# Row-maximum slots: a key quarter of both heads in layer 0, both heads on one key tile in layer 1

## What was changed

In layer 0 the units that hold a slot stay the same, but a slot now holds one quarter of the keys for both heads of a pair (one matmul on each row half) in place of two quarters for one head; each matmul signals, VectorE waits for two signals, and it writes two maxima per slot into a wider `mx`. In layer 1 a slot is what it was, but the units are others: of 13 taus six now hold two slots, four hold one and three none; before three held two and ten held one.

```diff
-def rowmax_slots():
+def spread_slots():
+    units = [13 * m + o for m in range(8) for o in (0, 1, 3, 4, 6, 8, 9, 11)]
+    return {u: (k, k // 8, k // 4 % 2, k % 4) for k, u in enumerate(units)}
+
+def paired_slots():
     at, seen = {}, [0, 0]
-    units = [13 * m + o for m in range(8) for o in (0, 1, 3, 4, 6, 8, 9, 11)]
+    units = [26 * m + o for m in range(4) for o in (0, 1, 2, 4, 5, 8, 9, 11, 12, 13, 16, 17, 18, 20, 21, 25)]
     for k, u in enumerate(units):
         j = 1 - u % 2
...
+        slots = SPREAD if first else PAIRED
-        mx = sb("mx", [P, QT, 2, HP, 2], F32)
+        mx = sb("mx", [P, QT, 2, HP, 4 if first else 2], F32)
+        RM_FILLED = 2 if first else 1
...
             def rowmax_slot(u):
-                k, j, p, qt, half = ROWMAX[u]
-                at = 64 * j
+                k, *what = slots[u]
...
                 pe.wait_ge(rm_free, k + 1)
-                for c in range(2):
-                    o = (2 * half + c) * RMO
+                if first:
+                    p, qt, quarter = what
+                    banks = [(0, quarter), (1, quarter)]
+                else:
+                    j, p, qt, half = what
+                    banks = [(j, 2 * half), (j, 2 * half + 1)]
+                for c, (j, quarter) in enumerate(banks):
+                    rows, o = slice(64 * j, 64 * j + MAX_ROW), quarter * RMO
                     mm = nc.tensor.matmul(rowmax[k % 2][:, 512 * c:512 * c + RMW],
-                                          qx[at:at + MAX_ROW, nxt, p, qt * P:(qt + 1) * P],
-                                          kx[at:at + MAX_ROW, nxt, p, o:o + RMW], start=True, stop=True)
-                mm.then_inc(rm_filled, 1)
+                                          qx[rows, nxt, p, qt * P:(qt + 1) * P],
+                                          kx[rows, nxt, p, o:o + RMW], start=True, stop=True)
+                    if first:
+                        mm.then_inc(rm_filled, 1)
+                if not first:
+                    mm.then_inc(rm_filled, 1)
...
-                    dve.wait_ge(rm_filled, k + 1)
+                    dve.wait_ge(rm_filled, RM_FILLED * (k + 1))
                     src = rowmax[k % 2][:, :].rearrange("q (c k) -> q c k", c=2)[:, :, 0:RMW]
                     if first:
-                        nc.vector.tensor_reduce(mx[:, qt, j, p, half:half + 1], src, AX.XY, ALU.max)\
+                        p, qt, quarter = what
+                        nc.vector.tensor_reduce(mx[:, qt, :, p, quarter], src, AX.X, ALU.max)\
                             .then_inc(rm_free, 1)
```

More of the change, by code:

```diff
@@ L65, in rowmax_slots @@
     return at
-ROWMAX = rowmax_slots()
 HALF_K = NRM // 2
 HALF_TAU = TAUS // 2
-assert all((k < HALF_K) == (p < HP // 2) == (u < UNITS // 2) for u, (k, j, p, qt, half) in ROWMAX.items())
+SPREAD, PAIRED = spread_slots(), paired_slots()
+assert all((k < HALF_K) == (p < HP // 2) == (u < UNITS // 2) for u, (k, p, *_) in SPREAD.items())
+assert all((k < HALF_K) == (p < HP // 2) == (u < UNITS // 2) for u, (k, j, p, *_) in PAIRED.items())
 def width(t):
@@ L406, in pe_body @@
                     score_unit(2 * tau, bank_a)
-                if mx_on and 2 * tau in ROWMAX:
+                if mx_on and 2 * tau in slots:
                     rowmax_slot(2 * tau)
@@ L412, in pe_body @@
                     score_unit(2 * tau + 1, bank_b)
-                if mx_on and 2 * tau + 1 in ROWMAX:
+                if mx_on and 2 * tau + 1 in slots:
                     rowmax_slot(2 * tau + 1)
@@ L619, in dve_body @@
                         .then_inc(mx_a_ready, 1)
-                if mx_on and u in ROWMAX:
-                    k, j, p, qt, half = ROWMAX[u]
+                if mx_on and u in slots:
+                    k, *what = slots[u]
                     if k == 0 and not first:
@@ L656, in dve_body @@
                     .then_inc(mx_b_ready, 1)
-                dve.sem_inc(rm_filled, -NRM)
+                dve.sem_inc(rm_filled, -RM_FILLED * NRM)
                 if not first:
```

## The program it belongs to

```python
scores = einsum('nqhd,nkhd->nhqk', q, k)          # 16 heads, 256 queries, 1601 keys
scores = where(mask == 0, NEG_INF, scores)
attn = softmax(scores / sqrt(D_K), axis=-1)       # needs the maximum of each row
out = einsum('nhql,nlhd->nqhd', attn, v)
x = x + tanh(g) * (out @ Wo.T + bo)
```

## The kernel as it stood

| what | value |
|---|---|
| time, median of 3 | 3730.19 us (3727.57 to 3732.1) |
| profiled execution | 3698.14 us, its span 3696.3 us |
| mean granted TensorE clock | 0.934 |
| TensorE matmul busy | 3360.3 us (91%) |
| VectorE busy | 2352.5 us (64%) |
| ScalarE busy | 2276.8 us (62%) |
| 600 to 1300 us (layer 0) | PE 685.88, DVE 560.01, ACT 562.14 us of 700, clock 0.97 |
| 2400 to 3200 us (layer 1) | PE 760.81, DVE 500.82, ACT 532.71 us of 800, clock 0.97 |

### Profiler output for the unedited kernel

One profiled execution on the slowest core, in us unless ns is written; L12 is line 12 of the kernel. 1 busy time (PEld: TensorE's weight loads), 2 busy tenths in 40 slices (PEclk: granted clock), 3 DMA queues, 4 the chain that ended last, 5 costly groups with the idle time before them and its releaser, 6 DMA issues. The chain is left out here.

```text
span 3696.3 us, 82020 instructions
## 1 busy us (share of the span) xinstructions
PE 3360.3 (91%) x31648; PEld 1396.6 (38%) x31648; DVE 2352.5 (64%) x4267; ACT 2276.8 (62%) x4426; POOL 753.3 (20%) x675
## 2 busy tenths in 40 slices
PE   1999999999999997669999999998999999969999
PEld 0233333333333333413333333333333333325665
DVE  2787878778787854456656665665656666515555
ACT  0187878878787885415666666666656666752222
POOL 3231212222211201242212222222212222000000
PEclk7599999999999998858999999999989999989999
DMA  5334433334433210173333234444333233110000
GB/s 103 68 64 85 81 75 65 64 70 97 76 78 65 51 18 7 43 116 79 73 70 79 52 77 85 86 86 86 73 66 80 49 78 76 26 36 4 6 6 9
DMA packets 90101, 231.78 MB, mean 63 GB/s; under 512 B 16169, under 2 KB 50393, under 8 KB 83578
## 3 DMA queue, kind: packets, MB, share of 16 engines
q1 hardware_dynamic: 86650, 213.86, 29.4%
q10 hardware_dynamic: 3072, 12.59, 1.5%
HBM read 158.56 MB, written 54.92 MB: 58 GB/s over the span
## 5 line engine op out<-in xcount | busy, mean ns | idle before, releaser
L528 ACT ACTIVATE probs<-a_scores 128x512 f32<-128x512 f32 (+1 forms) x3328 | 1800.8, 597 | 519.7 <-PE a_scores L355 468.1
L633 DVE CUSTOM_DVE_ANT_1 a_masked<-a_rowmax,a_mbias 128x802 bf16<-128x802 f32 x1024 | 996.0, 992 | 629.8 <-PE a_rowmax L386 628.7
L628 DVE TENSOR_REDUCE a_mx<-a_rowmax 128x1 f32<-128x802 f32 x1024 | 985.8, 989 | 303.4 <-PE a_rowmax L386 291.9
L386 PE MATMUL a_rowmax<-kx,qx 49*128 49x401 bf16 x4096 | 1018.6, 352 | 103.3 <-PEq L379 76.2
L367 PE MATMUL a_pv<-probs,vx 128*9 128x256 f32 (+1 forms) x13344 | 1054.0, 388 | 0.6 <-issue 0.2
L355 PE MATMUL a_scores<-qx,kx 52*128 52x256 bf16 (+1 forms) x6656 | 1021.2, 276 | 31.4 <-PEq L397 17.9
L355 PEld LDWEIGHTS a_scores<-qx,kx 52*128 52x128 bf16 (+1 forms) x6656 | 392.6, 97 | 695.8 <-ACT probs L528 290.1
L344 PE MATMUL a_scores<-a_mbiasT,ident_bf 64*64 64x512 bf16 x1536 | 316.9, 402 | 61.9 <-ACT probs L528 41.8
L367 PEld LDWEIGHTS a_pv<-probs,vx 128*9 128x9 f32 (+1 forms) x13344 | 198.5, 88 | 456.6 <-issue 335.0
L386 PEld LDWEIGHTS a_rowmax<-kx,qx 49*128 49x128 bf16 x4096 | 288.9, 96 | 208.8 <-issue 93.4
L664 POOL CAST a_nparts<-a_nm 128x16 bf16<-128x16 f32 x64 | 12.7, 198 | 1562.0 <-POOLq L675 1022.9
(11 more groups left out here) (139 smaller groups left out, 2285.4 us busy)
## 6 DMA issues: line engine op xcount, KB each, us to landing
key_parts<-a_kparts SPq DMA_DIRECT2D x64, 600.4 KB, 8.8
kx<-key_parts SPq DMA_DIRECT2D x128, 300.2 KB
a_ctxT<-in_ctxT SPq DMA_DIRECT2D x32, 800.5 KB, 4.5
kx<-key_parts SPq DMA_DIRECT2D x128, 200.1 KB
a_mask_in<-in_mask SPq DMA_DIRECT2D x16, 1601.0 KB, 17.1
kx<-key_parts SPq DMA_DIRECT2D x128, 100.1 KB
qx<-query_parts SPq DMA_DIRECT2D x128, 96.0 KB
a_mbiasX<-a_mbiasT ACTq DMA_DIRECT2D x32, 384.0 KB, 5.5
```

The costliest lines, as they stand in the source:

```text
L386: mm = nc.tensor.matmul(rowmax[k % 2][:, 512 * c:512 * c + RMW], qx[at:at + MAX_ROW, nxt, p, qt * P:(qt + 1) * P], kx[at:at + MAX_ROW, nxt ...
L528: nc.scalar.activation(probs[0:w, u % NPB, :], scores[bank][0:w, :], ACT.Exp, scale=SCALE)\
L628: nc.vector.tensor_reduce(mx[:, qt, j, p, half:half + 1], src, AX.XY, ALU.max)\
L633: nc.vector.tensor_tensor_reduce(masked[:, k % 2], src, over, 1.0, LOWEST, ALU.add, ALU.max, mx[:, qt, j, p, half:half + 1]).then_inc(rm_f ...
```

## Measured

Run time went down by 2.6%.

| | before | after |
|---|---|---|
| time, median of 4 | 3728.88 us (3706.74 to 3732.1) | 3620.47 us (3616.75 to 3624.17) |
| ratio to before | | 0.9739 (0.9711 to 0.9767) |
| profiled execution | 3698.14 us | 3616.75 us |
| layer 0, to the first weight load for `f_pb` of the network behind it | 1432.0 us | 1356.1 us |
| from there to the first weight load for `f_pg` of the experts (layer 1 in the main) | 1893.2 us | 1891.0 us |

The change takes 108 us off the median, but the two profiled executions are 81 us apart: the one of before is quicker than every timed run of before. In them 76 us lie in layer 0 and 2 us in layer 1.

The account below looks back on a forecast made before the run. TensorE was taken to bound the middle of both attention layers, with VectorE and ScalarE close behind in layer 0. 3730 less 40 (layer 0) and 25 (layer 1) gave 3665 us, range 3615 to 3718.

Parts of the forecast that it names:

- layer 0's balance of the two row halves: Layer 0, tau with one slot: one matmul on each half, 913 columns against 1,314, so 0.17 to 0.20 us less.
- The term for layer 0: Layer 0: a tau shrinks by about 0.05 us, more beside projections; 40 us credited over 52 taus and some 15 full batches.
- The floor: Layer 0: VectorE's reductions make 1.17 us per tau, ScalarE's exponentials 1.155, so a tau can shrink by only about 0.05.
- The loss that was expected where the slot stands between the two score units: Layer 0: some of the 0.17 to 0.20 us per tau is lost with the slot between the score units; no size given.
- VectorE's limit: VectorE slots take 0.99 us, with two rowmax banks; in layer 1 five slots fall in three taus, so TensorE waits at some.
- an empty tau should save about 0.33 us: Layer 1: a tau without a slot saves about 0.33 us, 12 per batch, 15 batches, 60 us; 25 credited after waits.
- The waits of bunched slots for VectorE: Layer 1: TensorE waits for VectorE at some fifth slots, so 25 us are credited in place of 60.
- The way to the other side: Layer 1's stalls, 0.44 us per four taus, cost 18 us net, layer 0 gains nothing: 3748 us; slower by over 0.2%: 0.09.

Follow-up runs that it names:

- the other kernel: The whole change, new slots in layer 0 and new units in layer 1, against the kernel before: 3620.47 us, ratio 0.9739.

## Afterwards

### Why the prediction was right, and where its terms were not

The forecast was 3665 us, 65 us less, in a range of 3615 to 3718; measured were 3620.47, 108 us less, 5 us inside the lower end. The direction and the main mechanism held, the sum was too small. A tau below is one step of a batch: the scores of one key tile, up to two slots of the row maximum (a slot is two matmuls that fill one of two rowmax tiles, which VectorE reduces and frees), then the values; a batch has 52.

**The main cause is layer 0's balance of the two row halves, and it was called.** The prediction said that the longer half of the array's rows sets a tau: with both 401-column matmuls of a slot on one half 1,314 columns, with one on each half 913, so 0.17 to 0.20 us less. A tau with one slot fell from 1.22 to 1.05 us, 0.17 us. With layer 0's part alone the kernel took 3642.37 us against 3723.54, 81 of the 108 us.

**The term for layer 0 was mis-sized: 40 us credited, 81 measured.** The 40 us were 0.05 us for each of 52 taus in 15 batches: VectorE's reductions were to hold a tau at 1.17 us, and the gain was counted down to there from the 1.22 us of a tau with one slot. The floor was right: after the change sixteen reductions, the work of 13 taus, run on end in 15.04 us, 1.16 us per tau. The start was not: ten taus of 1.22 and three of 1.38 us make 1.26. A batch without a jump of the loop fell by 3.9 us, from 76.0 to 72.1, which is 0.075 us per tau and 58 us over 15 batches. Nothing was credited for the rest: some 17 us more of the profiled executions' 76 lie at the start of the layer and behind the jumps, where TensorE's clock is at 1.2 GHz for 170 us of the layer, not 210. The loss that was expected where the slot stands between the two score units did not come; at the median a tau with one slot takes 1.05 to 1.06 us with the slot there or at the end.

**VectorE's limit gives part of it back, as feared.** A tau with two slots waits for a rowmax tile and went from 1.38 to about 1.47 us.

**Layer 1: about the right size (25 us credited, 29 measured, 22 with the loop of layer 1 written out), by the wrong way, so by luck.** The new units put the same slots into fewer taus and leave some empty. The step that failed is "an empty tau should save about 0.33 us". It saves 0.05: the mask matmuls that open the next tau need a score bank that the first exponential of this one still reads, so the tau takes 1.51 us although TensorE is done earlier. With the exponential cut to half its columns the same tau took 1.29 us, and the new units were then worth 45 us against old units with the same cut. The waits of bunched slots for VectorE were there too, up to 0.10 us in a tau with two slots. At full clock the two cancel: 97.8 to 98.2 us per batch without a jump before, 97.8 to 98.6 after. So the gain of layer 1's units lies elsewhere, and its cause is open. In three pairs of profiled executions that differ in these units alone (with layer 0 as before, with layer 0 changed, and with layer 1's loop written out) the new units spent 10, 68 and 44 us less at 1.2 GHz and were 4.6, 24.5 and 23.9 us quicker. But two executions with the same old units are 60 us apart in that time, so the pairs do not show that the units are what shortens it.

**The way to the other side** (bunched slots stall layer 1 by 18 us, layer 0 gains nothing, 3748 us) did not come: layer 0 had room down to VectorE's floor, and the stalls in layer 1 were met by what the empty taus gave.

### What to carry to other kernels

Where two halves of the array's rows run side by side, count the columns of each half between two points that need both, and split each small job over both halves rather than alternate jobs. Before you price an emptied step, follow the loop of its buffers: with three banks, two of them taken at once, the exponential held a step that had no TensorE work left to hold it. And compare a trace with the timed runs before you split a gain by it: the profiled execution of before was 31 us quicker than the median, and beside it layer 1's gain of 29 us looked like 2.

### What was not expected of the hardware

Matmuls on different row halves start out of the order of the program: in a tau whose program has two score matmuls on one half and then the two of the slot, a matmul of the slot started at 583.76 us, ahead of the second score matmul at 583.88. The Trainium skill, TensorE: Matmul & The Clock Gate, Part 3, has matmuls strictly in order of start and end; by these rows their starts are not so across row halves.

An idle time of 1.6 us in the midst of layer 1, behind two DMA issues on ScalarE's queue (2.2 us in which no exponential ran), was followed by 1.2 GHz from 2725 to 2748 us, with TensorE busy in nearly all of it; in the other kernel one of 1.38 us was followed by 3 us of it. Not each such idle time is. With layer 1's units alone TensorE idled 1.66 us from 2467.8 us on, and the clock (the third figure from the end) stayed at full speed:

```profile
2468.00:2470.00 2.00, 0.57 (x8) 0.41 (x7) 0.01 (x1) 0.16 (x1) 0.00 (x0) 1.00 0.00 0
```

Writing out the loop of layer 1, which takes away six jumps and the idle time at them, gave 54 us, 1.4%.
